# An earlier way for one graph's bf16 parts and a new order of work in an eight-core graph attention kernel

**Profiler page.** One profiled execution on the slowest core, in us unless ns is written; L12 is line 12 of the kernel. 1 busy time (PEld: TensorE's weight loads), 2 busy tenths in 40 slices (PEclk: granted clock), 3 DMA queues, 4 the chain that ended last, 5 costly groups with the idle time before them and its releaser, 6 DMA issues.

```text
span 97.7 us, 1595 instructions; the slowest of 8 cores (90.4 to 97.7 us)
## 1 busy us (share of the span) xinstructions
PE 75.8 (78%) x516; PEld 42.5 (44%) x516; DVE 69.6 (71%) x155; ACT 54.2 (56%) x78; POOL 57.3 (59%) x75
## 2 busy tenths in 40 slices
PE   5975799959659965999987944999959999997000
PEld 5941262113303431972854622365614657865000
DVE  3605899969999999205699999716794388699630
ACT  6032278973888565414476985965197774214510
POOL 6504989988999997020069945436509454343820
PEclk9999999999999999555599996559999999999965
DMA  1999999807656799710000000000000000000053
GB/s 11 309 275 277 351 277 315 292 20 256 224 188 136 179 240 250 210 49 1 0 0 0 0 0 3 7 3 0 0 0 0 0 3 7 0 0 0 0 149 86
DMA packets 6284, 10.06 MB, mean 103 GB/s; under 512 B 384, under 2 KB 3840, under 8 KB 6272
## 3 DMA queue, kind: packets, MB, share of 16 engines
q1 hardware_dynamic: 5744, 9.65, 33.7%
q10 hardware_dynamic: 528, 0.26, 0.9%
HBM read 7.81 MB, written 2.10 MB: 101 GB/s over the span
## 4 chain that ended last, share of the span: by engine, by line
PE 21%; DMA 16%; POOL 15%; DVE 15%; issue 12%; POOLq 7%; DVEq 4%; ACT 3%; SPq 1%
PE scores L598 8%; DMA QK<-qk_parts 7%; DVE TE L1226 5%; DMA qk_parts<-SPL 5%; DMA early_in<-early 4%; POOL ATM L1391 4%; PE shared L598 4%; PE outputs L775 3%; PE outputs L740 3%; DVE TE L1204 3%; DVE MX L1235 3%; POOL RAW L1423 2%; DVEq L1316 2%; POOL SPL L1411 2%; POOLq L1408 2%
## 5 line engine op out<-in xcount | busy, mean ns | idle before, releaser
L1051 ACT ACTIVATE TE<-TE 128x1024 f32<-128x1024 f32 (+1 forms) x33 | 33.5, 1034 | 18.5 <-DVE TE L1226 9.3
L1226 DVE SCALAR_TENSOR_TENSOR TE<-ATM,early_in,scores 128x1024 f32<-128x1024 f32 (+1 forms) x17 | 20.4, 1213 | 10.6 <-PE scores L598 10.5
L1391 POOL TENSOR_TENSOR ATM<-RAW,ZB 128x512 f32<-128x512 f32 (+1 forms) x12 | 18.2, 1549 | 5.3 <-DVE ZB L1187 5.3
L1204 DVE SCALAR_TENSOR_TENSOR TE<-ATM,early_in,scores 128x512 f32<-128x512 f32 x24 | 16.4, 737 | 1.2 <-PE scores L724 1.0
L598 PE MATMUL scores<-QK 96*128 96x256 bf16 x64 | 12.0, 320 | 4.0 <-DMA QK<-qk_parts 2.0
L724 PE MATMUL scores<-QM,KF 32*128 32x512 f32 x64 | 9.1, 637 | 5.0 <-DVE TE L1204 3.2
L598 PEld LDWEIGHTS scores<-QK 96*128 96x128 bf16 x64 | 6.6, 115 | 10.4 <-DVE TE L1226 5.6
L775 PE MATMUL outputs<-TE,V 128*32 128x256 f32 x128 | 9.7, 433 | 0.0
L740 PE MATMUL outputs<-TE,V 128*32 128x512 f32 x64 | 9.5, 671 | 0.0
L598 PE MATMUL scores<-RAW,X 128*128 128x256 f32 (+1 forms) x24 | 8.1, 459 | 1.4 <-ACT X L1083 1.2
L1423 POOL TENSOR_TENSOR RAW<-RAW,RM 128x1024 f32<-128x1024 f32 x2 | 4.7, 2362 | 5.7 <-ACT RM L1064 5.7
(11 more groups left out here) (145 smaller groups left out, 126.8 us busy)
## 6 DMA issues: line engine op xcount, KB each, us to landing
A<-adj SPq DMA_DIRECT2D x2, 1024.0 KB, 14.1
RAW<-adjT SPq DMA_DIRECT2D x3, 512.0 KB, 12.3
QK<-qk_parts SPq DMA_DIRECT2D x4, 384.0 KB, 6.7
fold_in<-folds SPq DMA_DIRECT2D x2, 512.0 KB, 10.3
qk_parts<-SPL SPq DMA_DIRECT2D x2, 384.0 KB, 3.0
late_in<-late SPq DMA_DIRECT2D x1, 582.0 KB, 8.0
RAW<-adjT SPq DMA_DIRECT2D x2, 256.0 KB, 4.4
qk_parts<-SPL SPq DMA_DIRECT2D x2, 256.0 KB, 3.7
```

The lines of the kernel that those rows point to most:

```text
L1051: nc.scalar.activation(TE[s % RING][:, e * n:(e + 1) * n], TE[s % RING][:, e * n:(e + 1) * n], ACT.Exp).then_inc(exped, 1)
L1204: last = nc.vector.scalar_tensor_tensor(TE[k % RING][:, e * N:(e + 1) * N], edges, we[:, h:h + 1], scores_of(k)[:, e, :], ALU.mult, ALU.add)
L1226: nc.vector.scalar_tensor_tensor(TE[k % RING][:, e * n:(e + 1) * n], ATM[1][:, bass.ds(signs[h] + half * NT * HALF + e * n, n)], we[:, h:h ...
L1391: last = G_.tensor_tensor(ATM[b][:, to:to + n], RAW[b][:, half, a:a + n], ZB[b][:, half, a:a + n], op)
```

**Starting point.**

| | value |
|---|---|
| time, median of 3 runs | 99.42 us (99.17 to 101.68) |
| profiled execution, its own time | 99.45 us |
| its span on the slowest core (core 1) | 97.7 us |
| spans of the 8 cores | 90.4 to 97.7 us |
| busy in core 1: PE, DVE, ACT, POOL | 75.8, 69.6, 54.2, 57.3 us |
| granted TensorE clock, core 1 and core 7 | 0.892 and 0.952 |
| chain that ended last: PE, DMA, POOL, DVE, issue | 21%, 16%, 15%, 15%, 12% |

**Computes.**

```python
def _L0_gnn_ref(h, edge, adj_mask, W_q, W_k, W_v, W_e, W_o):   # 512 nodes, D=128, H=8 heads of 16
    ...                                                        # q, k, v: (b, H, n, 16)
    edge_bias = jnp.einsum('bij,h->bhij', edge, W_e[:, 0])
    scores = jnp.einsum('bhid,bhjd->bhij', q, k) / math.sqrt(HD) + edge_bias
    scores = jnp.where(adj_mask[:, None], scores, -jnp.inf)
    attn = jax.nn.softmax(scores, axis=-1)
    out = jnp.einsum('bhij,bhjd->bhid', attn, v)
    ...
    return out @ W_o.T

def _L1_gnn_ref(feats, adj_mat, fc_w, fc_b, q_w, q_b, k_w, k_b, fp_w, fp_b):
    ...
    logits = q + jnp.swapaxes(k, -1, -2)
    masked = logits + (1.0 - adj_mat[:, None]) * NEG
    masked = jax.nn.leaky_relu(masked, negative_slope=0.01)
    attn = jax.nn.softmax(masked, axis=-1)
    out = attn @ feat_proj
    ...
    return jax.nn.sigmoid(out)

x = _layernorm(x + _L0_gnn_ref(x, adj, adj, ...), axis=-1)
x = _layernorm(x + _L1_gnn_ref(x, adj, ...), axis=-1)
```

**Modification.** Graph 1's columns are loaded ahead of the rest of their tensor. TensorE forms its q and k right after graph 0's first scores, ScalarE takes the high and the middle parts, and GpSimd does the two subtractions between graph 0's masks, whose order becomes 0, 2, 3, 1. GpSimd finds the zeros of graph 1's edges itself, which VectorE did before, and graph 0's row maxima are spread over more steps. The norm products are 128 columns wide where they were 2; they run from the last head to the first, so that each next one overwrites the columns not needed. From step 16 on every engine's order is a written list. The gathered rows of graph 1 have a buffer of their own.

```diff
+    WIDE = 128
+    MIDDLE_AT = (1, 2)
+    V_AT = 6
+    MASK_ORDER = (0, 2, 3, 1)
...
-        GT = QM[2]
+        GT = [QM[2], ATM[1][:, 0:N]]
...
             sp.dma_start(RAW[0][:, 0, 0:N], adjT[0, 0][:, 0:N]).then_inc(first_ld, 16)
+            sp.dma_start(xT[1], late[:, 0:N]).then_inc(cols_ld, 16)
             sp.dma_start(RAW[0][:, 0, N:2 * N], adjT[0, 0][:, N:2 * N]).then_inc(adjT_ld[0][0], 16)
-            sp.dma_start(late_in[:], late).then_inc(late_ld, 16)
+            sp.dma_start(late_in[:, N:], late[:, N:]).then_inc(late_ld, 16)
...
             scores_row(0)
+            pe.wait_ge(cols_ld, 16)
+            mm(O_BANK[:], wqT, xT[1]).then_inc(q_ps, 1)
+            pe.wait_ge(q_odd, 1)
+            mm(M_BANK[0], wkT, xT[1]).then_inc(k_ps, 1)
...
                 if r == 7:
-                    for h in range(H):
-                        last = mm(M_BANK[0][:, 2 * D + 2 * h:2 * D + 2 * h + 2], fcT[:, h, :], qkcol)
+                    for h in reversed(range(H)):
+                        end = 2 * D + 2 * h + 2
+                        last = mm(M_BANK[0][:, end - WIDE:end], fcT[:, h, :], late_in[:, QKC + 2 - WIDE:QKC + 2])
...
-            for s in range(FIRST, SLOTS):
...
+            scores(17)
+            largest_to_columns(0)
+            scores(18)
+            values_row(ROWS_0 - 1)
+            scores(19)
+            scores(20)
+            outputs_to_rows(0, 0)
+            outputs_to_rows(0, 1)
+            norms()
...
+            def middle_part(a):
+                act.wait_ge(below_high[a], 1)
+                nc.scalar.copy(SPL[:, a, 1, :], RES[:, a, :]).then_inc(middle[a], 1)
...
-            for j in range(NT):
-                masks_row(j)
-            split(0)
-            split(1)
+            masks_row(0)
+            less_high(0)
+            less_high(1)
+            masks_row(2)
+            masks_row(3)
+            low_part(0)
+            low_part(1)
+            masks_row(1)
+            fold_bias()
             masks_half(0)
...
```

More of the change, by code:

```diff
@@ L55, in gnn_kernel @@
     KR = HD * len(PARTS)
[L57 to L67, removed]
+    WIDE = 128
+    MIDDLE_AT = (1, 2)
+    V_AT = 6
+    MASK_ORDER = (0, 2, 3, 1)
+    MASKED_BY = tuple(MASK_ORDER.index(j) for j in range(4))
     ctx = ExitStack()
@@ L244, in gnn_kernel @@
         k_high = sem("k_high")
+        below_high = [sem(f"below_high{a}") for a in range(2)]
+        middle = [sem(f"middle{a}") for a in range(2)]
+        cols_ld = sem("cols_ld")
         v_sb = sem("v_sb")
@@ L872, in second_sums, with norms, largest_to_columns, count_bad @@
                 for t in rows:
-                    last = mm(sum_bank[p][:, t * P:(t + 1) * P], GT[:, t * P:(t + 1) * P], wf[:], False, t == rows[-1])
+                    last = mm(sum_bank[p][:, t * P:(t + 1) * P], GT[PIECES[p][0]][:, t * P:(t + 1) * P], wf[:], False, t == rows[-1])
                 if half == PIECES[p][1][-1]:
                     last.then_inc(z_ps, 1)
+            def norms():
+                pe.wait_ge(fcb_sum, 1)
+                mm(M_BANK[2][:, D:2 * D], ones[:], FB[:, 0, :])
+                pe.wait_ge(fold_sq, 1)
+                mm(M_BANK[2][:, 0:4 * H], ones[:], nsq[:]).then_inc(norm_ps, 1)
+            def largest_to_columns(b):
+                pe.wait_ge(maxed, NT * b + NT)
+                if b == 0:
+                    pe.wait_ge(biased, FIRST - 1)
+                else:
+                    pe.wait_ge(norm_sb, 1)
+                for t in range(NT):
+                    last = nc.tensor.transpose(M_BANK[1 + b][:, t * P:(t + 1) * P],
+                                               MX[:, b, t, 0:1].to_broadcast([P, P]), ident[:])
+                last.then_inc(max_ps, 1)
+            def count_bad():
+                pe.wait_ge(bad, 1)
+                mm(M_BANK[0][0:B, 0:1], checks[:], ones[:, 0:1]).then_inc(bad_ps, 1)
+            def order_bad():
+                pe.wait_ge(bad_col, 1)
+                mm(M_BANK[0][0:1, P:P + 2 * B + 1], fcol[:], tri[:]).then_inc(order_ps, 1)
             pe.wait_ge(cleared, 1)
@@ new lines, in fast_tensor @@
+            scores(17)
[7 more added lines that the diff above has]
+            norms()
+            scores(21)
+            values(0, (0, 1))
+            scores(22)
+            scores(23)
+            normed_to_columns(0)
+            values(0, (2, 3))
+            project_out(0)
+            outputs_to_rows(1, 0)
+            outputs_to_rows(1, 1)
@@ new lines, in fast_tensor @@
+            scores(24)
+            scores(25)
+            values(1, (0, 1))
+            values(1, (2, 3))
+            largest_to_columns(1)
+            normed_to_columns(1)
+            scores(26)
+            gather_both(0)
+            scores(27)
+            outputs_to_rows(2, 0)
+            outputs_to_rows(2, 1)
+            scores(28)
+            project_out(1)
+            gather_both(1)
+            normed_to_columns(2)
+            scores(29)
+            values(2, (0, 1))
+            scores(30)
@@ new lines, in fast_tensor @@
+            values(2, (2, 3))
+            scores(31)
+            project_out(2)
+            outputs_to_rows(3, 0)
+            gather_both(2)
+            gather_both(3)
+            values(3, (0, 1))
+            values(3, (2, 3))
+            rows_in(0, 0)
+            outputs_to_rows(3, 1)
+            second_sums(0, 0)
+            rows_in(0, 1)
+            normed_to_columns(3)
+            second_sums(0, 1)
+            project_out(3)
+            gather(1, 0, (0, 1))
+            gather(2, 1, (0, 1))
@@ L999, in fast_scalar @@
+            rows_in(1, 0)
+            gather(1, 0, (2,))
+            gather(2, 1, (2,))
+            gather(1, 0, (3,))
+            count_bad()
+            gather(2, 1, (3,))
+            second_sums(1, 0)
+            rows_in(2, 1)
+            second_sums(2, 1)
+            order_bad()
         def fast_scalar(act):
@@ L1017, in copy_v, with outputs_out, exp @@
                                src.rearrange("p (h d) -> p h d", d=HD)).then_inc(v_sb, 1)
+            def outputs_out(q):
+                g, half = BLOCKS[q]
+                act.wait_ge(valued, G + q + 1)
+                act.wait_ge(o_rows, G * half + G)
+                nc.scalar.copy(OS[:, half, g, :], O_BANK[:, (q % 2) * HALF:(q % 2 + 1) * HALF]).then_inc(o_sb, 1)
+            def exp(s):
+                n = NT * HALF // parts_of(s)
+                for e in range(parts_of(s)):
+                    act.wait_ge(biased, s + e + 1)
+                    nc.scalar.activation(TE[s % RING][:, e * n:(e + 1) * n], TE[s % RING][:, e * n:(e + 1) * n],
+                                         ACT.Exp).then_inc(exped, 1)
@@ new lines, in first_rows, with normed_out @@
+            def first_rows(r):
+                b, half = ROWS[r]
+                act.wait_ge(y_rs, r + 1)
+                for t in range(TH_):
+                    i = half * TH_ + t
+                    last = nc.scalar.activation(X1[b][:, i, :], y_bank[:, t * P:(t + 1) * P], ACT.Identity,
+                                                bias=NM[:, 0, i:i + 1], scale=RS[:, 0, i:i + 1])
+                last.then_inc(x1_sb, 1)
+            def normed_out(r):
+                act.wait_ge(on_cols, r + 1)
+                if r:
+                    act.wait_ge(y_ps, r)
+                nc.scalar.copy(ONT[:], on_bank).then_inc(on_sb, 1)
@@ new lines, in one_hot, with gathered_out @@
+            def one_hot(b, half):
+                act.wait_ge(less_max, 2 * b + half + 1)
+                nc.scalar.activation(RAW[b][:, half, :], RAW[b][:, half, :], ACT.Relu, bias=ones[:, 0:1],
+                                     scale=STEEP).then_inc(onehot, 1)
+            def gathered_out(p):
+                cols = slice(piece_tiles(p).start * P, piece_tiles(p).stop * P)
+                act.wait_ge(gathered, p + 1)
+                nc.scalar.copy(GT[PIECES[p][0]][:, cols], gather_bank[p][:, cols]).then_inc(g_cols, 1)
@@ new lines, in result_0, with sums_tanh @@
+            def result_0():
+                act.wait_ge(u_rs, 1)
+                for t in range(NT):
+                    last = nc.scalar.activation(OUT[0][:, t, :], U[0][:, t, :], ACT.Identity, bias=NM[:, 1, t:t + 1],
+                                                scale=RS[:, 1, t:t + 1])
+                last.then_inc(out_sb[0], 1)
+                act.wait_ge(out_sb[0], 1)
+                store_piece(act, 0)
+            def sums_tanh(p):
+                cols = slice(piece_tiles(p).start * P, piece_tiles(p).stop * P)
+                act.wait_ge(z_ps, p + 1)
+                nc.scalar.activation(flat3(TH[PIECES[p][0]][:, piece_tiles(p), :]), sum_bank[p][:, cols], ACT.Tanh,
+                                     scale=0.5).then_inc(z_tanh, 1)
@@ L1028, in fast_scalar @@
             nc.scalar.activation(QM[1][:], M_BANK[0], ACT.Copy, scale=pmask[:, 1:2]).then_inc(q_odd, 1)
-            for s in range(SLOTS):
+            high_q(O_BANK[:])
+            high_k(M_BANK[0])
```

(132 more changed lines are left out.)

195 lines of the change are left out of this document (41 added, 154 removed).

**Predicted.** The slowest core was taken as bound by a late stack, then by TensorE at half clock. Sum: 99.4 - 3 (clock) - 0.5 (zeros) - 1 (order) + 0.3 (wide products) = 95.2 us, range 91.5 to 99.3.

**After the run.** The change made the kernel faster: 91.84 us, median of four runs (91.34 to 92.38), beside 99.30 us (98.86 to 101.68) of the kernel before. The ratio is 0.927, with a 95% interval of 0.916 to 0.937. The profiled execution took 92.01 us. Its cores span 87.6 to 90.2 us, where those of before span 90.4 to 97.7 us: between the two profiled executions the slowest core gained 7.5 us and the fastest 2.8.

What follows compares the result with a forecast made beforehand.

Steps and rivals of the forecast that it cites:

- charged the wide products 0.3 us: At the norm products ahead of step 16: making them wide adds 0.3 us to the time.
- The term of 3 us for the clock: From 40 to 46 us on the slowest core: VectorE falls 5.5 us behind, of which 3 us are counted as gained.
- The fall that "may still" come: On some core the clock may still fall, there or later; hence only 3 of 5.5 us are counted.
- The stack at 34 to 35 us: Ahead of step 16: last part at 21.5 us, 3.5 earlier, stack at 34 to 35, so TensorE need not stand still.
- The terms of 0.5 us and 1 us for VectorE's zeros and for the order: VectorE loses graph 1's zeros, about 2 us, counted 0.5; the order after step 16 closes waits for scores, 1 us net.
- The way to the other side: Clock falls anyway at another pause, and GpSimd's zeros and bias fold hold back step 16: 101.8 us; slower had chance 0.08.
- The tail: From the last exponential to the store, some 20 us, said to stay nearly as it is.

**Why the prediction was right, and where it was too small.**

The main cause of the measured outcome is that the slowest core no longer falls far behind the others, since no core falls to half clock at 38 to 48 us any more. In the profiled executions three of eight cores fell there before and none of sixteen, in two executions, after. Over 33 runs of the kernel before, the slowest core's span is 95.3 us on average and the median core's 91.5; over eight runs of the changed kernel they are 90.2 and 89.35. So 3.0 of these 5.1 us are the distance of the slowest core from the median one. The other 2.2 us are gained by the median core, through the schedule and a later fall of the clock that fewer cores have.

That the falls are a cause is shown: with the norm products made wide and nothing else, the profiled execution has none at 38 to 48 us, the cores whose mean granted clock is under 0.93 went from 27 of 152 to 1 of 80, and the time from 97.35 to 95.73 us. How much of the 7.5 us they are is open. The wide products took away 1.6 us. By the runs of the kernel before it is up to 4.5 us, since the 7 of 33 in which no core is under 0.93 have a median of 94.82 us, and those beside the result had 99.30; but that compares different sets of runs, and a low mean clock can come from a fall elsewhere too. Added one after the other, the parts of the change took the kernel from 97.35 to 95.73 us (wide products), to 93.79 (new order and the work ahead of step 16) and to 91.84 and 92.22 us (earlier stack), 5.1 to 5.5 us in all. The rest of the 7.5 is that the kernel before read 99.30 us beside the result; in three other sets of runs its median was 97.35, 94.86 and 99.61 us.

- *What bounds the kernel.* The prediction said that the slowest core is bound by a late stack and then by TensorE at half clock from 38 to 48 us, which puts VectorE 5.5 us behind. For the slowest core, and for two others of the profile, this was right. With the wide products alone the median core stayed at 91.4 us and only the slow ones gained. It left out a second fall, between 52 and 66 us, which seven of eight cores had before, the slowest too, and three of eight after. One core that had waited 1.70 us for the stack and fell only there had a span of 93.8 us.
- *What lets the clock fall.* The prediction gave the whole credit to the earlier stack and charged the wide products 0.3 us. This step was half wrong, as both guard the clock. Wide products alone kept it over waits for the stack of 1.27 and 1.53 us. The change with narrow products kept it because no core waited (91.90 us, none of 40 cores under 0.93). With the new order alone, so with narrow products and a late stack, 5 of 32 cores are under 0.93, and one fell at 40 us that had not waited for the stack at all. With wide products and a late stack, a core fell behind a wait of 2.36 us. A wait by itself does not decide: with narrow products a core that waited 1.08 us fell, and others that waited 1.2 to 1.7 us did not. The products' own price was 0.1 us on a core at full clock (1.95 and 2.05 us for the eight), and no effect on the time of the whole change could be seen (91.90 us without them, 91.84 and 92.22 with).
- *The term of 3 us for the clock.* The runs do not fix its size: 1.6 us by the wide products alone, up to 4.5 by the runs of the kernel before. The fall that "may still" come does come, at 56 to 60 us on three of eight cores, but it was there before on seven of eight. In the profile after, these three are the slowest cores, and the slowest is only 2.6 us behind the fastest.
- *The stack at 34 to 35 us.* The last part was ready at 21.8 us where 21.5 was forecast, yet the stack was in at 35.8. The time from the last part to the end of the last read rose from 12.5 to 14.0 us: the last read kept its length (6.95 and 6.54 us), and the last write was set off 2.3 us behind the part instead of 0.9. With the waits for the stack down from 1.1 to 2.0 us on four cores to 0.4 on two, the earlier stack did its work all the same. With the stack made in the old way and all else changed, the kernel took 93.79 us, so it is worth 1.6 to 2.0 us. On the four cores that did not wait for it before, it alone gave nothing: their first scores of step 16 started at 35.3 to 35.7 us, and in the changed kernel those of all cores at 34.8 to 35.9.
- *The terms of 0.5 us and 1 us for VectorE's zeros and for the order.* As a sum, 1.5 us, they were a little small: put on top of the wide products, the new order with these moves gave 1.9 us (95.73 to 93.79). The reason given for the 0.5, that cores at full clock are bound by TensorE where the zeros were, was misread: from 22 to 30 us VectorE of core 7 was busy throughout and TensorE for 5.9 of 8 us. And as separate terms they were the wrong question. With wide products, the early way of the parts in the old order raised the median core by 1.35 us; with VectorE's work ahead of step 16 lightened as well the kernel took 97.94 us; the written order without the early way took 93.79; all together 91.84. The gain is in the fit of the parts. On core 7 the last four steps of graph 1 run in one piece (4.98 us, where they took 7.06), and GpSimd's subtractions start at 41.0 us on the slowest core, where in the old order they started at 44.1.
- *The way to the other side.* It named a fall at another pause and GpSimd holding back a step. The whole change has neither in full. But the kernel with everything except the written order shows just that, VectorE waiting 3.82 us for masks ahead of step 24 and all eight cores at half clock in that stretch, 97.94 us. It was at step 24 and not at step 16. For its 101.8 us the prediction gave no sum.
- *The tail.* It was to stay, and it grew a little: on core 7 from the end of step 31 to the end of the span it is 21.6 us before and 22.3 after.

The range, 91.5 to 99.3 us, held the time near its lower end, and the direction was right; the size was 4.2 us forecast and 7.5 measured. That the measured size came out so large is in part chance, by the spread of the kernel before from one set of runs to the next.

**What to carry to other kernels.**

When the time is that of the slowest of several cores, read all of them first: one core in five of the kernel before had a low clock, and such a core was the slowest in 25 of 33 runs, while the wide products, which took that away, did not move the median core. Keep TensorE fed around a wait that some cores have, by a shorter wait or by wider products that cost 0.1 us. And moving work to an engine with room can need another order of work to be a gain: the moves of this change made the kernel slower in the old order (95.84 to 97.94 us) and belong to the fastest one in the new. Which part of the new order makes them pay is not shown.

**What the runs showed of the hardware.**

- The same program on cores beside one another keeps or loses the clock. In the profile of before, cores 1, 3 and 6 waited 1.96, 1.08 and 1.35 us for the stack and fell to 1.2 GHz at 38 to 40 us; core 4 waited 1.70 us and stayed at 2.4 GHz there. In the profile of after, TensorE of cores 5 and 6 had the same pauses from 51 us on, 0.91, then 0.66, then 1.11 and 1.10 us. Core 5 kept its clock and core 6 fell in the product behind them, which took 1.10 and 1.85 us:

```profile
57.05 1.10 PE L597 MATMUL scores<-RAW,X 128*128 128x512 f32 x2 [1.11 <-ACT QM L1112]
```

```profile
57.02 1.85 PE L597 MATMUL scores<-RAW,X 128*128 128x512 f32 x2 [1.10 <-ACT QM L1112]
```

  The Trainium skill (TensorE: Matmul & The Clock Gate, Part 1) says that the gate follows TensorE's recent activity and that the hardware looks at it in a window that runs free of the kernel, so that the moment of a change varies from run to run; this case's traces agree, in that equal pauses ended at two different clocks on cores 5 and 6.
- Width was nearly free. The eight norm products took 1.95 us at 2 columns and 2.05 us at 128, at full clock. All else being the same, 1 of 80 cores had a mean clock under 0.93 with the second and 27 of 152 with the first.
- GpSimd is much slower than VectorE in making zeros: 3.63 us for one 128x1024 comparison from f32 to bf16, where VectorE took 0.68 us at best and 1.89 us at worst. The Trainium skill (GPSIMD Engine Reference, Performance versus the Vector engine) measures an f32 addition at 1.96 times VectorE's time. This comparison is at 5.3 times VectorE's shortest and 1.9 times its longest, so for it the measured rows decide. Whether moving it paid by itself no run shows.
